# Routed attentions of a four-layer gated cross-attention kernel: the expert choice of a group placed in one turn, its scatters three quarters of a turn earlier

### Which function is being tuned?

```python
x = x + tanh(g_xattn[0]) * L0_xattn(layernorm(x), ctx, ctx)     # with rotary k and v
x = x + tanh(g_ffn[0])   * L0_ffn(layernorm(x))                 # layer norm again, top 2 of 8, and a shared expert
x = x + tanh(g_xattn[1]) * L1_xattn(...);  x = x + tanh(g_ffn[1]) * L1_ffn(...)
x = x + tanh(g_xattn[2]) * L2_xattn(...);  x = x + tanh(g_ffn[2]) * L2_ffn(...)
x = x + tanh(g_xattn[3]) * L3_xattn(layernorm(x), ctx, ctx)
x = x + tanh(g_ffn[3])   * L3_ffn(layernorm(x))                 # top 2 of 8

def L3_ffn(x):                       # L0_ffn chooses likewise, with a softmax over the two chosen
    probs = softmax(x @ router_w.T)
    top_p, top_i = top_k(probs, 2)
    top_p = top_p / (top_p.sum(-1) + 1e-8)
    cw = (one_hot(top_i, 8) * top_p[..., None]).sum(1)
    return sum(cw[:, e:e+1] * (new_gelu(x @ w1[e].T + b1[e]) @ w2[e].T + b2[e]) for e in range(8))
```

### What was edited?

In each odd turn from the fifth on, VectorE now does all of a group's choice: `probabilities` and `first_choice` in slot 0, `second_choice` and `counts` in slot 1, nothing in slot 2, `places` and `gates` in slot 3 (before: one each in slots 0 to 3, with `places` and `gates` in slots 0 and 2 of the turn that follows). TensorE's `rank` goes from slot 3, ahead of the transposes, to the end of slot 2. ScalarE's `rank_out` and `expo2` go from the start of slot 3 into slot 2. GpSimd's scatter number k goes three slots forward, so that 48 indirect DMAs instead of 54 are left after the last turn, four instead of six of them ahead of layer 0's barrier and 44 instead of 48 behind it.

```diff
--- before.py
+++ after.py
@@ -604,7 +604,7 @@
                             .then_inc(m[f"sd{g % 4}"], 16)
 
                 def behind_weighing(u, s):
-                    k = 4 * (u - 6) + s - 3
+                    k = 4 * (u - 6) + s
                     if k >= 0:
                         e.wait_ge(pv_ps, K0 + lay * TILES + u * LT + s + 1)
                         scatter(k)
@@ -633,14 +633,14 @@
                     if lay == 0:
                         rope_k(None, u + 2)
                     behind_weighing(u, 3)
-                first = 4 * (CHUNKS - 6) - 3
+                first = 4 * (CHUNKS - 6)
                 norm(CHUNKS - 2)
-                for k in range(first, 8 * (NG - 3)):
-                    scatter(k)
+                scatter(first)
+                scatter(first + 1)
                 norm(CHUNKS - 1)
                 if lay == 0:
                     barrier(e, 0)
-                for k in range(8 * (NG - 3), 8 * NG):
+                for k in range(first + 2, 8 * NG):
                     scatter(k)
 
             def route1(i, u):
@@ -946,10 +946,6 @@
                             expo((u - 5) // 2)
                         if s == 1 and inside:
                             q_out(lay, None, u + 1)
-                        if s == 3 and u >= 5 and u % 2 == 1:
-                            rank_out((u - 5) // 2)
-                            if lay == 0:
-                                expo2((u - 5) // 2)
                         if s == 3 and u + 2 <= CHUNKS:
                             xt(ATT[lay], None, u + 2)
                         if inside:
@@ -959,12 +955,16 @@
                             v_out(lay, None, u + 1)
                         if s == 1 and 0 <= c < CHUNKS:
                             turned(c)
+                        if s == 2 and u >= 5 and u % 2 == 1 and lay == 0:
+                            expo2((u - 5) // 2)
                         if s == 2 and 0 <= c < CHUNKS:
                             logits_out(c)
                         if s == 2 and inside and lay == 0:
                             v_place(u + 1)
                         if s == 2 and inside:
                             k_out(lay, None, u + 2)
+                        if s == 2 and u >= 5 and u % 2 == 1:
+                            rank_out((u - 5) // 2)
                     if inside:
                         inverse(lay, None, u)
 
@@ -1375,8 +1375,6 @@
                             route(c)
                         if s == 3 and 0 <= c < CHUNKS:
                             e.wait_ge(m["lg"], c + 1)
-                        if s == 3 and u >= 5 and u % 2 == 1:
-                            rank((u - 5) // 2)
                         if inside:
                             p_turn(lay, None, *ahead(u, s, 1))
                         if s == 3 and u >= 5 and u % 2 == 1:
@@ -1389,6 +1387,10 @@
                             v_proj(lay, None, u + 1)
                         if s == 2 and inside:
                             k_proj(lay, None, u + 2)
+                        if s == 2 and u >= 5 and u % 2 == 1:
+                            if c < CHUNKS:
+                                e.wait_ge(m["lg"], c + 1)
+                            rank((u - 5) // 2)
                         if s == 3 and 0 < u <= CHUNKS:
                             out_proj(lay, None, u - 1)
                 e.wait_ge(m["seq"], MSTEPS[lay] * (NG - 1) + 20)
@@ -1911,8 +1913,7 @@
                     shift(lay, None, 0, s)
                 for u in range(CHUNKS + 5):
                     odd = u % 2 == 1 and u >= 5
-                    done = u % 2 == 0 and u >= 6
-                    ga, gb, gn = (u - 5) // 2, (u - 6) // 2, (u - 4) // 2
+                    ga, gn = (u - 5) // 2, (u - 4) // 2
                     inside = u < CHUNKS
                     for s in range(LT):
                         if inside:
@@ -1922,27 +1923,24 @@
                                 x_update(lay, None, u - 2)
                             if odd:
                                 probabilities(ga)
-                            if done:
-                                places(gb)
+                                first_choice(ga)
                         if s == 1:
                             if u + 2 <= CHUNKS:
                                 ln_stats(None, u + 2)
                             if 2 <= u < CHUNKS + 2:
                                 stats(u - 2)
                             if odd:
-                                first_choice(ga)
+                                second_choice(ga)
+                                counts(ga)
                         if s == 2:
                             if u + 2 <= CHUNKS:
                                 ln_apply(ATT[lay], None, u + 2)
-                            if odd:
-                                second_choice(ga)
-                            if done:
-                                gates(gb)
                         if s == 3:
                             if 2 <= u < CHUNKS + 2:
                                 apply(u - 2)
                             if odd:
-                                counts(ga)
+                                places(ga)
+                                gates(ga)
                             if u % 2 == 0 and 0 <= gn < NG:
                                 shifted(gn)
                     if inside:
```

### Where does the old version spend its time?

The page is one execution under the profiler, slowest core; times in us unless marked ns, Lnnn a source line. Parts: engine busy times, 40 slices in busy tenths (PEclk is TensorE's granted clock), DMA queues, the critical chain, the costliest instruction groups (busy, mean ns, idle before and its releaser), DMA issues. The chain is left out here.

```text
span 3076.3 us, 74490 instructions
## 1 busy us (share of the span) xinstructions
PE 2479.2 (81%) x28262; PEld 1759.6 (57%) x28262; DVE 1562.8 (51%) x4269; ACT 1388.4 (45%) x2066; POOL 984.5 (32%) x1065
## 2 busy tenths in 40 slices
PE   4788885479997799989999968888688888078883
PEld 2454543268886456557777745555445555078772
DVE  3567777234443577732222226777658887223332
ACT  2555553123332566645445435555456555044441
POOL 4446765514443111100000000111111445634444
PEclk9999997689998899989999989999889999599997
DMA  3011111146664222100000001111111111256566
GB/s 102 22 22 37 40 43 32 36 125 197 197 195 134 82 56 55 42 9 0 0 0 0 0 24 37 39 33 38 35 29 30 42 50 49 77 160 192 190 189 221
DMA packets 143817, 220.16 MB, mean 72 GB/s; under 512 B 27178, under 2 KB 94514, under 8 KB 143027
## 3 DMA queue, kind: packets, MB, share of 16 engines
q1 hardware_dynamic: 96930, 90.25, 11.5%
q10 hardware_dynamic: 29232, 90.37, 9.3%
q0 software_dynamic: 17408, 36.21, 3.4%
HBM read 157.48 MB, written 43.61 MB: 65 GB/s over the span
## 5 line engine op out<-in xcount | busy, mean ns | idle before, releaser
L1631 DVE TENSOR_REDUCE mx<-psS 128x16 f32<-128x1024 f32 x264 | 322.0, 1220 | 289.6 <-PE psS L1173 278.6
L671 POOL DMA_INDIRECT yg<-ysb,yidx x288 | 280.4, 974 | 460.3 <-DVE ysb L2072 220.9
L783 ACT ACTIVATE work<-psT 128x1024 f32<-128x1024 f32 x260 | 266.1, 1024 | 213.1 <-PE psT L1182 211.0
L777 ACT ACTIVATE work<-work 128x1024 f32<-128x1024 f32 x264 | 278.2, 1054 | 135.9 <-DVE work L1633 132.1
L1633 DVE TENSOR_TENSOR work<-psS,mx 128x1024 f32<-128x1024 f32 x264 | 323.2, 1224 | 9.0
L470 POOL TENSOR_TENSOR ve<-mv,eps 128x4 f32<-128x4 f32 x85 | 17.2, 203 | 968.0 <-DVE mv L1607 967.8
L1173 PE MATMUL psS<-kexp,qT 64*64 64x512 f32 x2112 | 304.1, 646 | 23.3 <-DMA kexp<-kT 12.5
L1182 PEld LDWEIGHTS psT<-ident,work 128*128 128x128 f32 x2080 | 236.2, 145 | 131.0 <-issue 74.0
L1182 PE MATMUL psT<-ident,work 128*128 128x128 f32 x2080 | 284.6, 281 | 3.1 <-ACT work L783 2.4
L1490 PEld LDWEIGHTS psY<-w_ffn,work 128*128 128x128 f32 x2016 | 248.6, 192 | 9.7 <-DVE work L2049 1.2
L1490 PE MATMUL psY<-w_ffn,work 128*128 128x128 f32 x2016 | 249.5, 276 | 1.6 <-DVE ysb L2072 1.0
(11 more groups left out here) (255 smaller groups left out, 4501.8 us busy)
## 6 DMA issues: line engine op xcount, KB each, us to landing
w_ffn<-in_wmoe ACTq DMA_DIRECT2D x72, 578.0 KB
w_ffn<-in_wmoe ACTq DMA_DIRECT2D x72, 576.0 KB
ctxT<-in_ctxT SPq DMA_DIRECT2D x76, 256.0 KB
xin<-xg SPq DMA_DIRECT2D x144, 132.0 KB
kexp<-kT SPq DMA_DIRECT2D x1152, 16.0 KB
gio<-yg SPq DMA_DIRECT2D x16, 512.0 KB, 4.0
work<-yg SPq DMA_DIRECT2D x16, 512.0 KB, 6.4
yg<-ysb,yidx POOLq DMA_INDIRECT x288
```

The source lines that it names most:

```text
L671: e.indirect_dma_start(out=yg, out_offset=bass.IndirectOffsetOnAxis(ap=yidx[:, b, t:t + 1], axis=0), in_=ysb[:, b, t, :], in_offset=None, ...
L777: e.activation(sc[:, s % 2], sc[:, s % 2], ACT.Exp).then_inc(p_ok, 1)
L783: e.activation(pT[:, s % 2, :], psT[:, :], ACT.Copy).then_inc(pt_ok, 1)
L1631: e.tensor_reduce(mx[:, :], src, AX, ALU.max).then_inc(s_max, 1)
```

### How long did it take before?

| | before |
|---|---|
| time, median of 3 (lowest to highest) | 3073.36 us (3072.8 to 3081.31) |
| the profiled execution: its own time / its span | 3078.12 us / 3076.3 us |
| mean granted TensorE clock | 0.924 of full speed |
| busy over the span: TensorE / VectorE / ScalarE / GpSimd | 2479.2 / 1562.8 / 1388.4 / 984.5 us |
| 300 to 400 us (first routed attention): TensorE / VectorE / GpSimd busy | 81.92 / 78.40 / 69.42 us |
| 2300 to 2400 us (last routed attention): TensorE / VectorE / GpSimd busy | 90.01 / 82.09 / 21.21 us |
| 560 to 600 us (behind the first): TensorE / GpSimd busy, clock | 9.06 / 22.49 us, 0.54 |
| 2640 to 2660 us (behind the last): TensorE / GpSimd busy, clock | 0.00 / 15.12 us, 0.50 |

### What happened to the run time?

Change in run time: +0.74%.

| | before | after |
|---|---|---|
| time, median (lowest to highest) | 3076.8 us (3072.8 to 3081.31, 10 runs) | 3101.15 us (3091.65 to 3103.59, 9 runs) |
| ratio after to before, 95% interval | | 1.0074 (1.0062 to 1.0087) |
| span of the profiled execution | 3076.3 us | 3101.8 us |
| first routed attention: from `aT` of turn 4 to `aT` of turn 15 | 299.4 us | 317.5 us |
| ... from that last `aT` to the first load of the experts' rows (`xin`) | 155.6 us | 150.2 us |

The kernel is slower by 0.74%, about 23 us. The four lower rows come from the starts of `aT` and `xin` in the timelines, so each is of one execution. They cut the span where the change acts: the tails behind the turns got 5.5 and 6.5 us shorter, the turns 18.1 and 19.5 us longer, which makes 25.7 us.

A forecast was written before the change was run, and what follows sets the result against it. It took GpSimd's scatters to bound behind each routed attention, and TensorE and VectorE releasing each other within the turns. Tails -14, layer 0's turns +10, layer 3's -3: about -7 us, 3066 us, within 3052 to 3080 us.

The forecast's parts named there:

- Tails, 14 us less: Behind both routed attentions: fewer indirect DMAs left, 7.7 us off layer 3, 5.1 plus about 1 us off layer 0.
- First attention, 9 to 10 us more: Layer 0's turns: `places` and `gates` in slot 3 add 1.6 us per odd turn, +8 us; slot 1's growth partly shows.
- a fuller slot 1: Slot 1 of the odd turns in both attentions: grows by 0.8 us, which partly shows.
- Last attention, 3 us less: Layer 3's turns: about 0.4 us lands per odd turn, TensorE's 1.59 us wait for `mask` goes; perhaps 3 us back.
- The strongest other way, 3090 us by crowded slots 1 and 3: Both attentions: crowding costs 3 us in ten odd turns and the last, outweighing tails; slower by over 0.3% had chance 0.17.

### Why was the prediction wrong?

The main cause, stated outright: the change makes the tails (from the last turn's division to the experts' first rows) 12 us shorter, near the 14 us forecast, but the turns of the two routed attentions 37.6 us longer. In the last one, which became 19.5 us longer, most of it comes from TensorE's rank having gone ahead of slot 3's scores: it must wait for ScalarE's copy of the logits, which stands behind a late exponential. With the rank alone put back behind the scores that attention's turns got 11.8 us shorter and the kernel's ratio fell from 1.0074 to 1.0028; with the copy alone put ahead of the exponential they got 9.9 us shorter (ratio 1.0035). In the first one, which became 18.1 us longer, the largest share that a run gave back comes from `places` and `gates` standing ahead of the division `aT` that ends the turn: moved alone into the next turn they gave 7.1 us there (ratio 1.0042), and 12.5 us once the rank and the other steps stood as before (ratio from 1.0019 to 0.9972). Of these, 3.9 and 7.9 us are in the odd turns, where the steps stand; 3.6 and 3.2 us are one even turn that had run at a low clock. The rest of the first attention's loss is not traced to one part.

**Tails, 14 us less: held, at 12 us.** The prediction had 7.7 us off the last attention's tail and 6.1 us off the first's, by six and four indirect DMAs at 1.28 us. Measured 6.5 and 5.5 us, together 11.9 us before rounding. With the scatters alone put back the tails got 5.8 and 5.1 us longer again and the ratio rose from 1.0074 to 1.0116. That the shared expert's end would follow the last scatter held to a tenth of a microsecond: 59.6 us behind it in both kernels.

**First attention, 9 to 10 us more: right in kind, half in size.** The prediction took 1.6 us for each of five odd turns, because VectorE had 0.51 us of slack ahead of `aT`, and a part of 0.8 us for a fuller slot 1. The mechanism is there: `aT` came 0.03 to 2.24 us behind `rden` in the six odd turns, 7.4 us in all. The fuller slot 1 is there, too: slot 2's maximum came 0.8 us later behind the turn's start, in four of six odd turns 14.0 us instead of 13.2 us. Two things were left out. `apply`, ahead of it in that slot, takes longer in this attention, where GpSimd's rotary products run beside it, so the slack is less than one turn showed: four of its instructions took 1.98 us in the turn that was read, 1.11 us in a quiet one and 3.26 us with the choices back in their slots. And TensorE's clock was taken as unchanged. The even turns 6 to 14 lost 3.4 us, and all of it stands in turn 8: 30.5 us instead of 26.9 us, at a granted clock of 0.83 instead of 0.94, while the others took 26.8 to 27.0 us. TensorE was busy 26.2 of its 30.5 us and 21.1 us of an even turn at 1.00; ahead of it TensorE had stood 2.5 us behind the late `aT`. Turns of 30.1 and 30.6 us at 0.83 stand in two more of the five kernels tried here that have `places` ahead of the division, and in none of the other three; whether the late division brings them was not tested. With the rank put back this attention's turns got 4.4 us shorter, but 3.4 us of that is this turn, and the rank itself waited for nothing here.

**Last attention, 3 us less: wrong, and this step failed.** The prediction said that TensorE "no longer waits 1.59 us for `mask`, as the rank comes behind the slot's other work". The wait for `mask` did go, but the diff carries a second wait with the rank, for the copy of chunk c's logits. It used to stand in slot 3 behind the scores, so that these (1.09 us) were already out while TensorE waited; at the end of slot 2 it stands ahead of them. The copy comes behind the exponential of the tile whose subtraction the fuller slot 1 had made late, so six ranks waited 2.4 to 3.2 us, and VectorE's next maximum with them. The result was 19.5 us more, not 3 us less. The forecast also took slot 1's 0.8 us to show in part; it stretched slot 1 by 9.7 us over the six odd turns, and the emptied slot 2, which gives 8.1 us back when the rank stands behind the scores, cost 5.0 us more instead. With each of these waits TensorE's granted clock fell, in turn 11 from 1.00 up to 2530 us to 0.78 from 2535 to 2541 us, and its busy time in this attention rose from 211.35 to 219.47 us; but with the copy put ahead, where the odd turns ran at 0.98 to 1.00, the stretch from slot 3's maximum to the division took the same 37.5 us in six turns, so the low clock was no part of this loss to speak of. Why there is such a wait: the copy reads and the rank writes columns of the same accumulator `psX`. The Trainium skill, PSUM — Partial Sum Buffer, section "PSUM bank collisions raise a hardware error", says that two engines must be kept apart by bank and partition quadrant, even where the columns differ. No run here took that wait away; the copy was moved to where it costs less.

**The strongest other way, 3090 us by crowded slots 1 and 3:** the sign and nearly the size, but half the mechanism. The crowding of slots 0 and 1 costs little by itself. With the rank back behind the scores, putting the two choices and the counts back as well changed the ratio from 1.0028 to 1.0019, within their intervals (1.0010 to 1.0046 and 1.0006 to 1.0031). What slot 1 loses (9.7 us over six turns of the last attention), an empty slot 2 gives back (8.1 us).

**What stays open.** With the rank, the choices and the counts back in their places and `places` and `gates` in slot 0 of the next turn, the scatters three slots sooner do pay: 0.9972 (0.9957 to 0.9986). But the turns are still 4.1 and 5.1 us longer than before. In the last attention 4.7 us of it lie beside the dozen steps in slot 0 of the even turns. Whether the earlier scatters add to it was not separated: with them alone put back the turns of the changed kernel got 2.9 and 2.4 us shorter, in one execution of each. The shares above overlap, as a late step costs only where no later wait hides it, and they must not be added up.

### What carries over to other kernels?

When a small step is moved in an in-order program, list every wait that moves with it, ask what each one's releaser stands behind on its own engine, and what stands behind the step on this one: here a wait whose releaser had come early for its old place held up the scores for 2.4 to 3.2 us in each odd turn. Read an engine's slack ahead of a step from several turns, since a stretched neighbour eats it. Compare the granted clock of a turn as well as its waits: the one even turn that lost 3.6 us ran at 0.83. And test a bundle of moves apart: the earlier scatters, with the gates they need moved up and all the rest undone, make the kernel 0.28% faster, while the bundle made it 0.74% slower.

### What did the runs show of the hardware?

VectorE's scaling of four 128x128 tiles in SBUF took 1.11 us in nearly every turn of the last attention. In the first, where GpSimd runs elementwise products of 1.28 us each, the four took 1.98 us in the turn shown and 3.26 us in one turn of another kernel. The timelines, one row from each of the attentions before the change:

```profile
436.30 1.98 DVE L1832 TENSOR_SCALAR gio<-x_sb,mmv,mrstd 128x128 f32<-128x128 f32 x4
...
2509.24 1.11 DVE L1832 TENSOR_SCALAR gio<-x_sb,mmv,mrstd 128x128 f32<-128x128 f32 x4
```

The Trainium skill, SBUF — State Buffer, section "SBUF: two separate sides", says that VectorE in its faster modes and GpSimd share a pair of ports by an exclusive lock, so that one blocks the other for a whole instruction. The trace agrees: single instructions of that group have a median of 0.34 us and reach 1.96 us in the first attention before the change, and at most 0.43 us in the last. No run took GpSimd's products away.

While GpSimd sent its 44 or 48 indirect DMAs in a row behind the first attention, the shared expert nearly stopped: ScalarE copied transposed rows for it at 544.49, at 578.17 and at 595.74 us, and from 602.76 us on, the last scatter (588.53 us) being out, once each 3.05 us. The same was seen after the change, with these copies at 560.26, 590.45 and 607.35 us and the last scatter at 600.48 us. TensorE's granted clock was 0.54 from 560 to 600 us before the change. No run shows why the engines stood.

With more waits between its products TensorE's granted clock was lower: 0.83 instead of 0.94 in turn 8 of the first attention, which followed a wait of 2.5 us, and 0.96 instead of 0.99 over the last, with its six waits of 2.4 to 3.2 us. In turn 8, in which TensorE was busy for 26.2 of 30.5 us, the turn was 3.6 us longer; at the end of the last attention's odd turns, 8.1 us more of busy time cost nothing that can be seen.
